# Selective scan: where the state sum is copied, and where gate and output work stand in a group of tokens

**Profiler page.** One profiled execution on the slowest core, in us unless ns is written; L12 is line 12 of the kernel. 1 busy time (PEld: TensorE's weight loads), 2 busy tenths in 40 slices (PEclk: granted clock), 3 DMA queues, 4 the chain that ended last, 5 costly groups with the idle time before them and its releaser, 6 DMA issues. The chain is left out here.

```text
span 5272.7 us, 85711 instructions
## 1 busy us (share of the span) xinstructions
PE 3716.6 (70%) x28907; PEld 2598.8 (49%) x28907; DVE 3681.2 (70%) x4478; ACT 2557.7 (49%) x4164; POOL 2356.6 (45%) x1532
## 2 busy tenths in 40 slices
PE   2996744455445458966925888888988888894594
PEld 1663323333333335655812555565555555563483
DVE  6882588889888888860046888888878888885101
ACT  1222455565555552222201666666766666684221
POOL 0220377777777761212021666666555666600202
PEclk9998867677776679978956999999999999996697
DMA  2000010000000010024622222222222222202254
GB/s 82 0 0 11 0 28 26 26 28 26 26 26 26 26 37 0 0 66 135 188 79 66 54 52 50 52 54 67 46 61 50 51 54 52 53 14 88 76 188 129
DMA packets 237294, 276.27 MB, mean 52 GB/s; under 512 B 63771, under 2 KB 185556, under 8 KB 235536
## 3 DMA queue, kind: packets, MB, share of 16 engines
q1 hardware_dynamic: 224032, 244.85, 16.9%
q0 software_dynamic: 8704, 24.35, 1.4%
q10 hardware_dynamic: 4224, 2.76, 0.2%
HBM read 152.60 MB, written 36.04 MB: 36 GB/s over the span
## 5 line engine op out<-in xcount | busy, mean ns | idle before, releaser
L2194 DVE TENSOR_TENSOR att_b_prob_low<-att_b_prob,att_b_prob_high 128x1024 f16<-128x1024 f32 (+2 forms) x640 | 765.5, 1196 | 189.1 <-ACT att_b_prob_high L2155 159.2
L2161 ACT ACTIVATE att_b_prob<-att_b_score,att_soft 128x1024 f32<-128x1024 f32 (+2 forms) x640 | 631.7, 987 | 194.5 <-PE att_b_score L2066 123.2
L2221 DVE TENSOR_REDUCE att_b_neg_max<-att_b_peek 128x1 f32<-128x1024 f32 (+1 forms) x748 | 667.9, 906 | 73.9 <-PE att_b_peek L2043 61.7
L1034 PE MATMUL mix_scan_hT<-ident,mix_scan_h 128*128 128x128 f32 x1024 | 254.9, 397 | 645.8 <-DVE mix_scan_h L982 592.3
L2155 ACT CAST att_b_prob_high<-att_b_prob 128x1024 f16<-128x1024 f32 (+2 forms) x640 | 588.0, 919 | 33.1 <-PE att_b_o L2094 16.1
L1034 PEld LDWEIGHTS mix_scan_hT<-ident,mix_scan_h 128*128 128x128 f32 x1024 | 177.4, 201 | 760.8 <-DVE mix_scan_h L982 498.0
L2090 PE MATMUL att_b_o<-att_b_vh,att_b_prob_high 128*128 128x65 f16 x4352 | 462.7, 195 | 93.9 <-DVE att_b_heads L2212 53.6
L2090 PEld LDWEIGHTS att_b_o<-att_b_vh,att_b_prob_high 128*128 128x128 f16 x4352 | 399.2, 98 | 217.3 <-DVE att_b_prob_low L2194 128.4
L967 DVE RECIPROCAL mix_scan_inv<-mix_scan_inv 128x512 f32<-128x512 f32 x128 | 426.4, 3331 | 55.5 <-POOL mix_scan_inv L846 55.5
L2092 PE MATMUL att_b_o<-att_b_vl,att_b_prob_high 128*128 128x64 f16 x4352 | 460.4, 193 | 0.0
L2094 PE MATMUL att_b_o<-att_b_vh,att_b_prob_low 128*128 128x65 f16 x4352 | 460.2, 194 | 0.0
(11 more groups left out here) (339 smaller groups left out, 9535.0 us busy)
## 6 DMA issues: line engine op xcount, KB each, us to landing
moe_w<-in_L_ffn_W_dram SPq DMA_DIRECT2D x64, 1024.0 KB, 8.0
mix_scan_b_row<-mix_b_rows SPq DMA_DIRECT2D x128, 256.0 KB, 3.1
att_b_crossed<-att_b_raw SPq DMA_DIRECT2D x512, 64.0 KB, 2.0
att_b_q_both<-att_b_halves SPq DMA_DIRECT2D x240, 64.0 KB, 2.0
att_b_k_twice<-att_b_halves SPq DMA_DIRECT2D x240, 64.0 KB, 2.0
moe_slots_in<-moe_route_zero SPq DMA_DIRECT2D x2, 4096.0 KB, 14.3
moe_exp_x<-moe_slots_in SPq DMA_DIRECT2D x32, 256.0 KB, 4.3
moe_slots_out<-moe_exp_y POOLq DMA_DIRECT2D x32, 256.0 KB, 6.7
```

The costliest lines, as they stand in the source:

```text
L1034: last = pe.transpose(hT_ps[:, j * D + m * P:j * D + (m + 1) * P], hs[:, b * W + m * GRP + t * P:b * W + m * GRP + (t + 1) * P], ident[:, :])
L2161: act.activation(prob[:, at:at + width], score[m % 2][:, 0:width], ACT.Exp, scale=soft[:, 0:1])\
L2194: dve.tensor_tensor(prob_low[:, at:at + width], prob[:, at:at + width], prob_high[:, at:at + width], ALU.subtract).then_inc(low_ready, 1)
L2221: last = dve.tensor_reduce(neg_max[:, first + col:first + col + 1], peek_bank(kind, s)[:, base:base + nb * P], AX.X, ALU.max, negate=True)
```

**Old kernel.**

| | before |
|---|---|
| median of the timed runs | 5273.28 us |
| profiled execution, its own time | 5274.34 us |
| span of the trace | 5272.7 us |
| mean granted TensorE clock | 0.853 |
| VectorE busy | 3681.2 us, 70% |
| TensorE matmul busy | 3716.6 us, 70% |
| ScalarE busy | 2557.7 us, 49% |
| GpSimd busy | 2356.6 us, 45% |
| scan instructions of the selective scan (L982) | 256, from 705.0 to 1945.6 us |

**Task.**

```python
A_bar = jnp.exp(dA)                                   # dA = Delta * A, for each channel and state
B_bar = jnp.expm1(dA) / (dA + 1e-06) * Delta[..., None] * B_proj[:, :, None, :]
def step(h, inp):
    a_t, b_t, c_t, u_t = inp
    h = a_t * h + b_t * u_t[..., None]
    y_t = jnp.sum(h * c_t[:, None, :], axis=-1)       # sum over the 16 states
    return (h, y_t)
_, ys = jax.lax.scan(step, h0, xs)
out = y * _silu(gate) @ W_out + residual
```

**Change tried.** Which half of the state sum is copied when, what each first sum of a new group waits for, and the units in which the left-over work of a group stands:

- ScalarE copies half 0 in unit 1, as before, and half 1 in unit 2, ahead of the hand-over (`take`) of that unit.
- TensorE's first sum into each half of a new group waits for the copy of that half alone; before, the first sum of half 0 waited for both copies.
- `turn_y` stands in units 1 and 5 (was 1 and 2), `gated` in 4 and 8 (was 1 and 2), `out` in 9 and 13 (was 4 and 6), `keep_two` in 6 and 14 (was 5 and 7), `add_out` in 12 and 15 (was 5 and 7).

```diff
+    TURN_AT, GATE_AT, OUT_AT, KEEP_AT, ADD_AT = (1, 5), (4, 8), (9, 13), (6, 14), (12, 15)
...
+                    if n == AHEAD and not first:
+                        copy_y(g - 1, 1)
                     if n >= AHEAD:
                         take(g, n - AHEAD)
                     elif not first:
                         take(g - 1, S_N + n - AHEAD)
-                    if n == 1 and not first:
-                        copy_y(g - 1)
-                    if n in (5, 7) and not first:
-                        keep_two(g - 1, (n - 5) // 2)
-
-            def copy_y(g):
-
-                for half in range(HALVES):
-                    act.wait_ge(summed, g * S_N * HALVES + (S_N - 1) * HALVES + half + 1 + PRIMED)
-                    if half == 0:
-                        wait_unless_first(act, y_turned, g * KD)
-                    act.copy(yT[:, half * (W // HALVES):(half + 1) * (W // HALVES)], yT_ps[half][:, :]).then_inc(y_copied, 1)
+                    if n == AHEAD - 1 and not first:
+                        copy_y(g - 1, 0)
+                    if n in KEEP_AT and not first:
+                        keep_two(g - 1, KEEP_AT.index(n))
+
+            def copy_y(g, half):
+
+                act.wait_ge(summed, g * S_N * HALVES + (S_N - 1) * HALVES + half + 1 + PRIMED)
+                if half == 0:
+                    wait_unless_first(act, y_turned, g * KD)
+                act.copy(yT[:, half * (W // HALVES):(half + 1) * (W // HALVES)], yT_ps[half][:, :]).then_inc(y_copied, 1)
...
-            copy_y(NG - 1)
+            for half in range(HALVES):
+                copy_y(NG - 1, half)
...
-                        if n in (1, 2):
-                            gated(g - 1, n - 1)
-                        elif n in (5, 7):
-                            add_out(g - 1, (n - 5) // 2)
+                        if n in GATE_AT:
+                            gated(g - 1, GATE_AT.index(n))
+                        elif n in ADD_AT:
+                            add_out(g - 1, ADD_AT.index(n))
...
-                if n == 0 and half == 0:
-                    wait_unless_first(pe, y_copied, g * HALVES)
+                if n == 0 and not (isinstance(g, int) and g == 0):
+                    pe.wait_ge(y_copied, (g - 1) * HALVES + half + 1)
...
-                    if n in (1, 2) and not first:
-                        turn_y(g - 1, n - 1)
-                    if n in (4, 6) and not first:
-                        out(g - 1, (n - 4) // 2)
+                    if n in TURN_AT and not first:
+                        turn_y(g - 1, TURN_AT.index(n))
+                    if n in OUT_AT and not first:
+                        out(g - 1, OUT_AT.index(n))
```

**Predicted.** VectorE was taken to set the scan's pace, idle 17.6 us at each of 7 turns. 5273 - 123 (waits removed) + 12 (given back) = 5162 us, 8 times in 10 between 5148 and 5182 us.

**After the run.** Faster: a run takes 2.4% less time than it did.

| | before | after |
|---|---|---|
| median | 5271.73 us (4 runs, 5268.24 to 5277.23) | 5146.76 us (4 runs, 5136.1 to 5150.29) |
| profiled execution, its own time | 5274.34 us | 5150.29 us |
| span of the trace | 5272.7 us | 5148.7 us |
| first to last scan instruction | 705.0 to 1945.6 us, 1240.6 us | 707.0 to 1828.5 us, 1121.5 us |
| span without that stretch | 4032.1 us | 4027.2 us |

The ratio is 0.9757, with a 95% interval of 0.9742 to 0.9773: faster by 125 us. Of the 124.0 us by which the two traces differ, 119.1 us lie between the first and the last scan instruction.

What follows compares the result with a forecast made beforehand.

Steps and rivals of the forecast that it cites:

- the give-back: Scan, each group turn: later copy and short wait delay ScalarE, leaving VectorE idle 1 to 2 us; 12 us in all.
- a slack of 0.9 us: Scan: about 0.9 us between GpSimd's product ending (723.34) and VectorE's reciprocal (724.28), set against ScalarE's estimated 2 us delay.
- the same distance as the gates: Left-over work of a group: output sums and residual adds also get about three units to be ready; no separate size given.
- The strongest way to the other side: Scan turns: second copy still holds denominators, gate waits return as GpSimd waits; 5276 us, no chance of its own given.

**Why the prediction was wrong: the cause and the waits were named rightly, what is given back was taken too large.**

- **The main cause, shown.** The time falls from 5271.73 to 5146.76 us because VectorE, which sets the pace of the scan, no longer stands idle for 4.9 to 6.5 us three times at each of the 7 turns of a group. These 21 waits were 123.0 us (42.9 us for GpSimd behind ScalarE's copy, 80.1 us before the gate products), as the forecast had it (123 us). VectorE's idle time between first and last scan fell from 147.9 to 24.5 us, 123.4 us less.
- **Two separate causes, both shown.** With only the copy by halves the scan stage lost 43.1 us and the 14 gate waits stayed (79.5 us); with only the gate and output work spread it lost 84.0 us and the wait behind the copy stayed (6.4 us at a turn). The first is ScalarE running in order: at the first turn its copy of the second half waited 5.69 us for a sum that TensorE makes only after the next group's first scan, and the denominators of the unit after stood behind the copy. The second is VectorE asking for a transpose in the same unit in which TensorE makes it.
- **The step that failed: the give-back.** The forecast let ScalarE lose 2 us at the later copy, set a slack of 0.9 us against it, and gave back 12 us of VectorE's idle time over the stage. The difference of its own two figures is 1.1 us for a turn, 7.7 us for seven, so 12 us was also more than they give. ScalarE's loss was right (1.59 us of wait and 0.59 us of copy, 2.2 us at the first turn). The slack held at four of the seven turns, where the reciprocal behind the second copy waited 0.95 to 1.04 us, 4.0 us together; at the other three it waited for nothing. At these three VectorE's factor product of that unit took 2.7 us, at the four about 2.0 us, so VectorE itself came later to the reciprocal. Behind the first copy 0.9 us of wait was left. Small waits elsewhere shrank by about as much (for GpSimd from 9.4 to 5.0 us, before the factor product from 14.2 to 13.2 us), which the forecast had not counted. So the idle time fell by as much as the 21 waits had been, and the 3.9 us between 123.0 us of waits and 119.1 us of scan stage come from VectorE's busy time, which grew by 4.4 us and for which the forecast had no term.
- **Where the 4.4 us are.** VectorE's factor product, 128x1024, took 234.6 us in 127 instructions after and 227.5 us before; smaller falls in other groups take back part of the 7.1 us. Its length follows GpSimd: one that began at 887.38 us, after GpSimd's 128x1024 product had ended (884.97 + 2.36 = 887.33), took 1.23 us; one that began at 851.25 us, inside GpSimd's product (850.54 + 2.35 = 852.89), took 2.72 us and ended 1.08 us after it. The Trainium skill, in "SBUF — State Buffer", section "Summary: rules for kernel authors", says that when a VectorE instruction has two SBUF inputs while a GpSimd instruction reads SBUF, the second one to issue is fully blocked until the first has finished. This trace agrees, with 1.23 against 2.72 us. Why these lengths add up to more after the change is not shown. That the long waits are gone does not explain it by itself: with the output work alone moved all of them stayed and VectorE's busy time still grew by 3.2 us, and with every step one unit behind its source none is left and it grew by 0.7 us. The two parts together bring 119.1 us and singly 43.1 + 84.0 = 127.1 us; of the 8.0 us between, 5.4 us are VectorE's busy time and 2.7 us its idle time.
- **The rest of the miss.** The forecast was 5162 us, 15 us above the result and its lower bound 5148 us, 1.2 us above. 8 us are the give-back (111 us of gain forecast, 119.1 us in the scan stage). 1.3 us are the starting point (5273 us taken, 5271.73 us measured). The other 6 us lie outside the scan stage, in code that the change does not touch; two traces of the changed kernel have 4027.2 and 4014.1 us there, so scatter can make this much, and no run shows another cause. The range was drawn without it.
- **What did not matter.** The forecast credited the output products and residual adds with the same distance as the gates. Moving them alone brought nothing (1240.9 against 1240.6 us in the scan stage): VectorE had not waited for them at the turns. The three units of distance for the gates were not needed either: with every step one unit behind its source the scan stage took 1116.0 us, even 5.5 us less, while it repeated within 0.1 us in the two traces of the change. And letting the first sum of a new group wait for its own half's copy alone, rather than for both, changed nothing (1121.4 against 1121.5 us).
- **The strongest way to the other side** was that the waits would come back as waits for GpSimd and nothing would be gained. Its mechanism is there, but small: 4.0 us came back behind the second copy at four turns, and with the copy by halves alone, where the gate waits still stand in between, none did. Of 123.0 us that is little, and VectorE's waits for GpSimd's first product fell in all from 52.3 to 9.9 us.

**What to carry to other kernels.**

When each engine runs its program in order and one of them sets the pace, put a consumer one unit of the loop behind its producer on another engine: here 5.7 us of wait vanished 14 times once each gate product stood one unit behind the transpose it reads, and further distance brought nothing. Look for an engine off the critical path that waits in front of work the pacing engine needs next; moving the waiting instruction behind that work was worth 6.2 us at each turn (43.1 us in 7). Here such idle time could be summed nearly in full: of 123.0 us in 21 waits the stage gave 119.1 us. What is given back is better read over all turns, with the lengths of instructions that overlap: behind the second copy three of the seven turns showed no wait and four 1.0 us each.

**What the runs showed of the hardware that was not expected.**

GpSimd's work lengthens VectorE's factor product without showing as a wait: the profile books it as busy time. The changed kernel's trace has 128 of these products. 110 began while a GpSimd product ran, and 109 of them ended 1.07 to 1.09 us after it (one 1.13 us); the other 18 took 1.22 or 1.23 us. So the busy time of such an instruction is not its work alone. Two rows after, GpSimd's product and VectorE's, where they do not overlap:

```profile
884.97 2.36 POOL L866 TENSOR_TENSOR mix_scan_dub<-mix_scan_factor,mix_scan_inv 128x1024 f32<-128x1024 f32 x1 [0.31 <-POOL mix_scan_inv L862]
...
887.38 1.23 DVE L977 TENSOR_TENSOR mix_scan_factor<-mix_scan_factor,mix_scan_tanh 128x1024 f32<-128x1024 f32 x1
```

Where they overlap, at 842.48 and at 851.25 us in the turn shown with the result, it took 1.62 and 2.72 us. At 851.25 us the end is 852.89 + 1.08 us; at 842.48 us GpSimd's product of the same shape (2.36 us from 840.66 us) ended at 843.02 us and VectorE's at 844.10 us, again 1.08 us later. The reciprocal, which reads one tensor, kept 3.32 to 3.35 us in every row shown, also beside GpSimd's products.
